# The product of attention and y, per graph of 64 nodes, in the two row halves of TensorE's array

## The chip, the cores and the metric

The kernel runs on the 8 cores of one Trainium2 chip. Each core has its own share of the graphs and nothing is exchanged between cores. The metric is the device time in microseconds of the slowest core.

## What is computed

There are 128 graphs of 64 nodes with 384 features each. One graph attention layer with a residual and a layer norm is applied. Cut to what matters:

```python
relevance = jnp.sum(hi_t * hj_t, axis=-1)            # per pair of nodes of one graph
masked = jnp.where(adj, relevance, NEG)
A = jax.nn.softmax(masked, axis=2)                   # 64 x 64 per graph
aggregated = jnp.einsum('bij,bjd->bid', A, h_syn)
h_syn = jax.nn.relu(aggregated @ gcn_w + gcn_b)
return h_syn @ Wo_w + Wo_b
...
x = _layernorm(x + _L0_gnn_ref(x, adj, ...), axis=-1)
```

The kernel takes the product with `gcn_w` first: y = x @ gcn_w, and then h = relu(A @ y + gcn_b). Everything is float32. Large products are split into high and low parts of a shorter format ("fp32r", `_hi` and `_lo`) and take three matmuls each; the product of attention and y is taken in plain float32.

## The kernel before, in words

A core has 16 graphs, that is 1024 tokens, in two groups (GROUPS, index g) of 512 tokens (TOK). A group is four tiles (TILES, index t) of 128 tokens, and a tile holds two graphs of 64 nodes. The 384 features are three chunks (KC, index c or k) of 128.

Every engine has its program written out by hand, with semaphores between them. TensorE's program (from line 759) goes: products of the weights; z of group 0 (`z_by_rows`); y of group 0 (`y_tile`); relevance of group 0 (`rel_part`, line 837); z of group 1; the first y tile of group 1; **h of group 0** (`h_part(0)`, lines 852 to 873); the other three y tiles of group 1; relevance of group 1; three output tiles of group 0 (`out_tile`, through the helper `product`, lines 763 to 765); the transposes of attention of group 1 (line 851); the fourth output tile; **h of group 1** (`h_part(1)`); the output of group 1 (`out_by_chunk`, lines 895, 896, 900 and 906), first for tiles 0 and 1 together, then for tile 2 and tile 3.

In `h_chunk` one matmul makes 128 features (its weights are `y_sb` of one tile and one chunk, 128 tokens by 128 features) of 128 tokens (its moving operand is a tile of `attnT`, the transposed attention, which holds the two graphs' 64x64 blocks on its diagonal and zeros elsewhere). It writes 128 columns of `col_ps[:, c, :]`, and each chunk c of `col_ps` is one PSUM bank. Each such matmul is plain float32 and appears in the trace as two weight loads and two matmuls.

`relu_part(g)` on ScalarE (line 430) reads chunk c of `col_ps` as soon as it is whole and writes `h_sb`; `h_split(g)` on VectorE makes the high part (line 595) and the low part (line 599) of chunks 0 and 1, while ScalarE makes the high part of the last chunk (line 434). `out_by_chunk` on TensorE starts with the chunk that is first ready. `rel_tile` (line 837) is the one place where the kernel already works per graph: it uses 64 of the array's columns for each of the two graphs of a tile, with all 128 rows.

The rest follows per output tile: VectorE adds the residual (line 625), takes statistics (630, 635, 640), GpSimd takes the power (359) and the shift (364), ScalarE or VectorE normalises (439, 661), and SyncE's queue stores.

Of the kernel before, what the change touches and what calls it, by code (L numbers as in the profile page):

```python
# [12 lines left out]
P = 128  # L13
# [6 lines left out]
def adj_resnorm_kernel(  # L20
# [26 lines left out]
    GROUPS, _, KC, TOK = xT.shape  # L47
    HID = KC * P
    TILES = TOK // P
    NODES = adj.shape[3]  # L50
    DEP = dep.shape[0]
    TYPES = dep.shape[1] - HID
    ACT_NORMS = GROUPS * TILES - 2
    SQUARE = 32
    YW = HID + 2

    ctx = ExitStack()
    with ctx:
# [6 lines left out]
        def sem(name):  # L65
            return ctx.enter_context(nc.semaphore(name))
# [25 lines left out]
        wo_hi = sb("wo_hi", [P, KC, HID], F32R)  # L92
# [11 lines left out]
        y_sb = [sb(f"y_sb{g}", [P, TILES, YW]) for g in range(GROUPS)]  # L104
# [5 lines left out]
        h_hi = [sb(f"h_hi{g}", [P, KC, TOK], F32R) for g in range(GROUPS)]  # L110
# [13 lines left out]
        attnT = sb("attnT", [P, TOK])  # L124
# [33 lines left out]
        col_ps = ps("col_ps", [P, KC, TOK])  # L158
        row_ps = ps("row_ps", [P, TILES, 512])
# [47 lines left out]
        attn_ready = sem("attn_ready")  # L207
        first_attnT_zeroed, first_attnT_ready = sem("first_attnT_zeroed"), sem("first_attnT_ready")
        attnT_done, attnT_ready = sem("attnT_done"), sem("attnT_ready")
        h_done = sem("h_done")  # L210
        relu_done = sem("relu_done")
        h_hi_ready, h_lo_ready = sem("h_hi_ready"), sem("h_lo_ready")
        h_last_hi_ready = sem("h_last_hi_ready")
# [20 lines left out]
        t_rel_done = sem("t_rel_done")  # L234
        t_exp_done = sem("t_exp_done")
        t_attnT_done = sem("t_attnT_done")
        t_h_done = sem("t_h_done")
        t_relu_done = sem("t_relu_done")
        t_out_done = sem("t_out_done")
        t_rstd_ready = sem("t_rstd_ready")  # L240
# [134 lines left out]
        def _(act):  # L375
# [5 lines left out]
            for c in range(KC):  # L381
                o = slice(c * P, (c + 1) * P)
# [34 lines left out]
            def attnT_part(g):  # L417
                act.wait_ge(attnT_done, g)

                act.wait_ge(h_done, KC * g)  # L420
                nc.scalar.activation(attnT[:], att_ps[:].rearrange("p t n -> p (t n)"),
                                     ACT.Identity).then_inc(attnT_ready, 1)

            def relu_part(g):
                for c in range(KC):
                    act.wait_ge(h_done, KC * g + c + 1)
                    if g >= 1:

                        act.wait_ge(h_lo_ready, KC * (g - 1) + c + 1)
                    nc.scalar.activation(h_sb[:, c, :], col_ps[:, c, :], ACT.Relu,  # L430
                                         bias=gcn_b_sb[:, c:c + 1]).then_inc(relu_done, 1)

                act.wait_ge(relu_done, KC * (g + 1))
                nc.scalar.activation(h_hi[g][:, KC - 1, :], h_sb[:, KC - 1, :], ACT.Identity).then_inc(h_last_hi_ready, 1)
# [28 lines left out]
            def part():  # L463
                for g in range(GROUPS):
                    start = T_FRONT + T_GROUP * g
                    act.wait_ge(t_vec, start + T_MASKED)
                    for t in range(TILES):
                        nc.scalar.activation(expd[:, t, :], masked[:, t, :], ACT.Exp, bias=neg_max[:, t:t + 1],
                                             accum_out=exp_sum[:, t:t + 1]).then_inc(t_exp_done, 1)
                    act.wait_ge(t_h_done, g + 1)  # L470
                    for c in range(KC):
                        nc.scalar.activation(h_sb[:, c, :], col_ps[:, c, :], ACT.Relu,
                                             bias=gcn_b_sb[:, c:c + 1]).then_inc(t_relu_done, 1)
                    act.wait_ge(t_vec, start + T_GROUP)
                    for t in range(TILES):
                        nc.scalar.activation(normed[g][:, t, :], res[:, t, :], ACT.Identity, bias=shift[:, t:t + 1],
                                             scale=rstd[:, t:t + 1]).then_inc(t_norm_done, 1)
# [4 lines left out]
        def _(dve):  # L482
# [14 lines left out]
            for e in range(KC):  # L497
                dve.wait_ge(w2_in[e], 16)
                nc.vector.tensor_copy(w2T_hi[:, e, :], w2T_sb[:, e, :]).then_inc(w2_hi_ready, 1)  # L499
                if e == 0:  # L500
                    for c in range(KC):
                        o = slice(c * P, (c + 1) * P)
# [27 lines left out]
            for c in range(KC):  # L530
                o = slice(c * P, (c + 1) * P)
# [57 lines left out]
                nc.vector.tensor_tensor(row_mask[:], row_kept[:], neg_mask[:, g], ALU.add).then_inc(soft_step, 1)  # L589

            def h_split(g):
                for c in range(KC):
                    if c < KC - 1:
                        dve.wait_ge(relu_done, KC * g + c + 1)
                        nc.vector.tensor_copy(h_hi[g][:, c, :], h_sb[:, c, :]).then_inc(h_hi_ready, 1)  # L595
                        dve.wait_ge(h_hi_ready, (KC - 1) * g + c + 1)
                    else:
                        dve.wait_ge(h_last_hi_ready, g + 1)
                    nc.vector.tensor_tensor(h_lo[g][:, c, :], h_sb[:, c, :], h_hi[g][:, c, :].bitcast(F32),
                                            ALU.subtract).then_inc(h_lo_ready, 1)  # L600
# [159 lines left out]
        def _(pe):  # L760
# [30 lines left out]
            for e in range(1, KC):  # L791
                pe.wait_ge(w1_lo_ready, KC + e)
                pe.wait_ge(w2_lo_ready, e + 1)
                for c in range(KC):
                    o = slice(c * P, (c + 1) * P)
                    mm = product(m_ps[:, c, :], w1T_hi[:, e, o], w1T_lo[:, e, o], w2T_hi[:, e, :], w2T_lo[:, e, :],
                                 False, e == KC - 1)
# [53 lines left out]
                    mm = nc.tensor.transpose(att_ps[:, t, :], attn[:, t, :], ident[:])  # L851
                mm.then_inc(attnT_done, 1)

            def h_chunk(g, c):
                for t in range(TILES):
                    o = slice(t * P, (t + 1) * P)
                    mm = nc.tensor.matmul(col_ps[:, c, o], y_sb[g][:, t, c * P:(c + 1) * P], attnT[:, o],  # L857
                                          start=True, stop=True)
                return mm

            def h_part(g):
                if g == 0:
                    pe.wait_ge(first_attnT_ready, 2 * (NODES // SQUARE) ** 2)
                else:
                    pe.wait_ge(attnT_ready, g)
                pe.wait_ge(y_ready, TILES * (g + 1))
                if g == 0:

                    pe.wait_ge(z_ready, KC * GROUPS)
                for c in range(KC):  # L870
                    if g >= 1:
                        pe.wait_ge(relu_done, KC * (g - 1) + c + 1)
                    h_chunk(g, c).then_inc(h_done, 1)

            def out_tile(g, t):
                o = slice(t * P, (t + 1) * P)
# [5 lines left out]

            def out_by_chunk(g, tiles):

                for k in range(KC):
                    if k < KC - 1:
                        pe.wait_ge(h_hi_ready, (KC - 1) * g + k + 1)
                    else:
                        pe.wait_ge(h_last_hi_ready, g + 1)
                    for t in tiles:  # L890
                        if k == 0:

                            pe.wait_ge(res_ready, TILES * (g - 1) + t + 1)
                        o = slice(t * P, (t + 1) * P)
                        nc.tensor.matmul(row_ps[:, t, 0:HID], h_hi[g][:, k, o], wo_hi[:, k, :], start=(k == 0), stop=False)
                        nc.tensor.matmul(row_ps[:, t, 0:HID], h_hi[g][:, k, o], wo_lo[:, k, :], start=False, stop=False)
                        if k == KC - 1:

                            pe.wait_ge(h_lo_ready, KC * (g + 1))
                            nc.tensor.matmul(row_ps[:, t, 0:HID], h_lo[g][:, k, o], wo_hi[:, k, :], start=False,  # L900
                                             stop=True).then_inc(out_done, 1)
                    if k < KC - 1:
                        pe.wait_ge(h_lo_ready, KC * g + k + 1)
                        for t in tiles:
                            o = slice(t * P, (t + 1) * P)
                            nc.tensor.matmul(row_ps[:, t, 0:HID], h_lo[g][:, k, o], wo_hi[:, k, :], start=False, stop=False)
# [32 lines left out]
            def part():  # L939

                pe.wait_ge(t_dep_in, 16)
                for side, weights in enumerate((w1e_emb_sb, t_dep)):
                    for c in range(KC):
                        mm = nc.tensor.matmul(row_ps[:, side, c * TYPES:(c + 1) * TYPES], weights[:, c * P:(c + 1) * P], t_embT,
                                              start=True, stop=True)
                mm.then_inc(t_c_done, 1)
                pe.wait_ge(t_vec, T_C1)
                for c in range(KC):
                    o, n = slice(c * P, (c + 1) * P), slice(c * TYPES, (c + 1) * TYPES)
# [4 lines left out]
                for e in range(KC):  # L954
                    mm = nc.tensor.matmul(row_ps[:, 3, 0:TYPES], ones[:], t_c12[:, e, :], start=(e == 0), stop=(e == KC - 1))
# [3 lines left out]
                for g in range(GROUPS):  # L959
                    if g >= 1:  # L960
                        pe.wait_ge(t_vec, T_TABLE + 2 + 2 * g)
                    for t in range(TILES):
                        o = slice(t * P, (t + 1) * P)
                        for k in range(KC):
                            mm = nc.tensor.matmul(row_ps[:, t, 0:SIDES * TYPES], xT_sb[g][:, k, o],
                                                  t_weights[:, k].rearrange("p s n -> p (s n)"),
                                                  start=(k == 0), stop=(k == KC - 1))
                    mm.then_inc(t_terms_done, 1)
                for g in range(GROUPS):
                    start = T_FRONT + T_GROUP * g  # L970
# [21 lines left out]
                        mm = nc.tensor.transpose(att_ps[:, t, :], attn[:, t, :], ident[:])  # L992
                    mm.then_inc(t_attnT_done, 1)
                    pe.wait_ge(t_vec, start + T_ATTNT)
                    for c in range(KC):
                        mm = h_chunk(g, c)
                    mm.then_inc(t_h_done, 1)
                    pe.wait_ge(t_relu_done, KC * (g + 1))
                    if g >= 1:
                        pe.wait_ge(t_vec, start)  # L1000
# [67 lines left out]
```

## Time and profile before

| | before |
|---|---|
| median of 3 runs | 83.12 us (82.71 to 83.61) |
| span of the profiled execution, slowest core | 80.8 us |
| spans of the 8 cores | 77.5 to 80.8 us |
| TensorE matmuls busy | 61.6 us, 76% |
| TensorE weight loads busy | 56.4 us, 70% |
| VectorE busy | 38.8 us, 48% |
| ScalarE busy | 30.3 us, 37% |
| GpSimd busy | 28.9 us, 36% |
| line 857 (the product that is changed), 48 matmuls | 5.7 us busy |

For the profiled execution the span (first to last instruction of the slowest core) is given and no device time of its own; the median of the runs lies 2.3 us above the span. "Busy" is the union of the spans of an engine's instructions. A matmul's record holds the time in which its results travel through the array as well as the time in which it streams its columns, so records that follow each other overlap, and the rate of the engine is read from the distance of their starts.

### The profile page before, as it was taken

Reading aid. Unit: us, or ns where it says so; the run is one execution under the profiler, and the core shown is the slowest. Engines: PE = TensorE matmul, PEld = TensorE weight load, DVE = VectorE, ACT = ScalarE, POOL = GpSimd, SP = SyncE. Lnnn points to the kernel's source line nnn. Section 1 sums busy time; section 2 is a strip of 40 time slices with the busy share of each in tenths; the row PEclk is TensorE's granted clock in tenths of the full one; section 3 lists DMA queues with packets and bytes.
Section 4 is the critical chain, followed back from the end, with each engine's and each line's share of the span. In section 5 each row is a group of like instructions: output and inputs, shape, how many; then the busy total and the mean of one; then the engine's idle time right before and its main releaser. Section 6 shows DMA issues by size and latency. Waiting matters only on the chain.

```text
span 80.8 us, 1126 instructions; the slowest of 8 cores (77.5 to 80.8 us)
## 1 busy us (share of the span) xinstructions
PE 61.6 (76%) x387; PEld 56.4 (70%) x387; DVE 38.8 (48%) x114; ACT 30.3 (37%) x65; POOL 28.9 (36%) x43
## 2 busy tenths in 40 slices
PE   4966999999999910000999999999999999994000
PEld 4836999877999810000777899998999999993000
DVE  0234359998060047196000001950879779698700
ACT  6003268907953201500003336834070248926200
POOL 5334240490000020007999999200100085056500
PEclk9999999999999999655558999999999999999965
DMA  0989899999983000000000000000000000262550
GB/s 24 219 151 252 286 344 317 297 356 325 367 285 118 27 0 0 0 4 0 0 0 0 0 0 8 0 0 0 0 4 0 0 8 0 78 223 97 197 193 16
DMA packets 4103, 8.48 MB, mean 105 GB/s; under 512 B 573, under 2 KB 2942, under 8 KB 4094
## 3 DMA queue, kind: packets, MB, share of 16 engines
q1 hardware_dynamic: 4094, 8.36, 33.2%
q8 instruction: 5, 0.08, 0.4%
q14 instruction: 4, 0.03, 0.2%
HBM read 6.79 MB, written 1.57 MB: 103 GB/s over the span
## 4 chain that ended last, share of the span: by engine, by line
PE 39%; DMA 20%; issue 15%; SPq 11%; POOL 5%; ACT 2%; DVE 2%; POOLq 1%
DMA xb<-in_xn_dram 20%; PE col_ps L857 7%; PE row_ps L763 5%; PE row_ps L764 5%; PE row_ps L765 5%; PE col_ps L763 4%; PE col_ps L764 4%; PE col_ps L765 3%; PE att_ps L837 2%; ACT normed L439 2%; POOL rstd L359 2%; SPq L278 2%; SPq L280 2%; SPq L277 2%; POOL xT_lo L340 2%
## 5 line engine op out<-in xcount | busy, mean ns | idle before, releaser
L763 PE MATMUL col_ps<-xT_hi,m_hi 128*128 128x512 f32 x9 | 4.7, 517 | 9.6 <-POOL xT_lo L340 9.6
L763 PEld LDWEIGHTS col_ps<-xT_hi,m_hi 128*128 128x128 f32 x9 | 2.2, 239 | 10.6 <-POOL xT_lo L340 10.3
L359 POOL TENSOR_TENSOR rstd<-var_eps,minus_half 128x1 f32<-128x1 f32 x8 | 4.7, 586 | 12.0 <-DVE var_eps L640 12.0
L595 DVE CAST h_hi<-h_sb 128x512 fp32r<-128x512 f32 x4 | 2.3, 580 | 12.9 <-ACT h_sb L430 12.9
L404 ACT ACTIVATE z_sb<-col_ps,w2c 128x512 f32<-128x512 f32 x6 | 3.9, 682 | 12.2 <-PE col_ps L765 12.2
L763 PE MATMUL row_ps<-gcn_hi,xT_hi 128*128 128x386 f32 x24 | 8.2, 343 | 0.0
L764 PE MATMUL row_ps<-gcn_lo,xT_hi 128*128 128x386 f32 x24 | 8.1, 339 | 0.0
L765 PE MATMUL row_ps<-gcn_hi,xT_lo 128*128 128x386 f32 x24 | 8.1, 339 | 0.0
L349 POOL TENSOR_TENSOR xb<-xb,wo_b_sb 128x384 f32<-128x384 f32 x8 | 7.8, 1000 | 0.0
L340 POOL TENSOR_TENSOR xT_lo<-xT_sb,xT_hi 128x512 fp32r<-128x512 f32 x3 | 3.7, 1260 | 7.6 <-issue 7.6
L409 ACT ACTIVATE y_sb<-row_ps 128x386 f32<-128x386 f32 x8 | 3.8, 490 | 5.4 <-PE row_ps L765 5.4
L857 PE MATMUL col_ps<-attnT,y_sb 128*128 128x128 f32 x48 | 5.7, 275 | 0.0
L857 PEld LDWEIGHTS col_ps<-attnT,y_sb 128*128 128x128 f32 x48 | 5.6, 192 | 0.0
L414 ACT ACTIVATE expd<-masked,neg_max 128x64 f32<-128x64 f32 x8 | 2.7, 336 | 7.1 <-DVE neg_max L554 7.1
L625 DVE TENSOR_TENSOR res<-row_ps,xb 128x384 f32<-128x384 f32 x8 | 4.4, 554 | 1.9 <-PE row_ps L765 1.1
L430 ACT ACTIVATE h_sb<-col_ps,gcn_b_sb 128x512 f32<-128x512 f32 x6 | 4.1, 688 | 3.1 <-PE col_ps L857 3.1
L327 POOL TENSOR_TENSOR w2T_lo<-w2T_sb,w2T_hi 128x386 fp32r<-128x386 f32 x3 | 3.0, 1007 | 5.7 <-DVE w2T_hi L499 5.7
L439 ACT ACTIVATE normed<-res,shift,rstd 128x384 f32<-128x384 f32 x6 | 4.0, 702 | 2.5 <-POOL shift L364 2.5
L764 PEld LDWEIGHTS row_ps<-gcn_lo,xT_hi 128*128 128x128 f32 x24 | 4.5, 189 | 0.1
L763 PEld LDWEIGHTS row_ps<-gcn_hi,xT_hi 128*128 128x128 f32 x24 | 4.5, 189 | 0.1
L765 PEld LDWEIGHTS row_ps<-gcn_hi,xT_lo 128*128 128x128 f32 x24 | 4.5, 188 | 0.0
L630 DVE BATCH_NORM_STATS2 stats<-res 128x6 f32<-128x384 f32 x8 | 4.5, 561 | 0.0
(106 smaller groups left out, 155.4 us busy)
## 6 DMA issues: line engine op xcount, KB each, us to landing
xb<-in_xn_dram SPq DMA_DIRECT2D x2, 768.0 KB, 16.7
out_dram<-normed SPq DMA_DIRECT2D x8, 192.0 KB, 2.0
xT_sb<-in_xT_dram SPq DMA_DIRECT2D x3, 256.0 KB, 7.1
xT_sb<-in_xT_dram SPq DMA_DIRECT2D x1, 768.0 KB, 11.5
w2T_sb<-in_w21T_dram SPq DMA_DIRECT2D x3, 192.0 KB, 4.4
w1T_sb<-in_w21T_dram SPq DMA_DIRECT2D x3, 192.0 KB, 5.2
gcn_sb<-in_gcn_w_dram SPq DMA_DIRECT2D x1, 576.0 KB, 8.8
normed<-in_w2n_dram SPq DMA_DIRECT2D x1, 576.0 KB, 10.1
```

The source lines that it names most:

```text
L340: nc.gpsimd.tensor_tensor(xT_lo[1][:, c, :], xT_sb[1][:, c, :], xT_hi[1][:, c, :].bitcast(F32), ALU.subtract).then_inc(x_lo_ready, 1)
L349: nc.gpsimd.tensor_tensor(xb[g][:, t, :], xb[g][:, t, :], wo_b_sb[:], ALU.add).then_inc(xb_ready, 1)
L359: nc.gpsimd.tensor_tensor(rstd[:, t:t + 1], var_eps[:, t:t + 1], minus_half[:, t:t + 1], ALU.pow).then_inc(rstd_ready, 1)
L404: nc.scalar.activation(z_sb[:, c, :], col_ps[:, c, :], ACT.Identity, bias=w2c1[:, c:c + 1]).then_inc(z_ready, 1)
L430: nc.scalar.activation(h_sb[:, c, :], col_ps[:, c, :], ACT.Relu, bias=gcn_b_sb[:, c:c + 1]).then_inc(relu_done, 1)
L439: nc.scalar.activation(normed[g][:, t, :], res[:, t, :], ACT.Identity, bias=shift[:, t:t + 1], scale=rstd[:, t:t + 1]).then_inc(norm_done, 1)
L625: nc.vector.tensor_tensor(res[:, t, :], row_ps[:, t, 0:HID], xb[g][:, t, :], ALU.add).then_inc(res_ready, 1)
L630: nc.vector.bn_stats(stats[:, t, :], res[:, t, :]).then_inc(stats_ready, 1)
L763: nc.tensor.matmul(out_ap, hi_l, hi_r, start=first, stop=False)
L764: nc.tensor.matmul(out_ap, hi_l, lo_r, start=False, stop=False)
L765: return nc.tensor.matmul(out_ap, lo_l, hi_r, start=False, stop=last)
L857: mm = nc.tensor.matmul(col_ps[:, c, o], y_sb[g][:, t, c * P:(c + 1) * P], attnT[:, o], start=True, stop=True)
```

## The change

`h_chunk`, with one matmul for a tile of two graphs, gives way to `h_graph`, with one matmul for one graph. It takes the graph's 64 rows of `y_sb` as weights (64 rows by 128 columns) and the graph's 64 rows and 64 columns of `attnT` as the moving operand. The second graph of a tile lies on partitions 64 to 127 and so in the other row half of the array. A chunk of a group thus takes 8 matmuls of 64 columns for 4 of 128.

`h_both` sets their order in three rounds. In a round the second graph of each tile and the first graph take turns, and they write to different chunks: round 0 writes the first graphs of chunk 0 and the second graphs of chunk 1, round 1 first graphs of chunk 1 and second of chunk 2, round 2 first of chunk 2 and second of chunk 0. Between rounds TensorE waits for its own earlier matmuls, so that the two halves are never in one bank. Chunk 1 is whole after round 1, chunks 0 and 2 after round 2; so `relu_part`, `h_split` and `out_by_chunk` now take the chunks in the order 1, 0, 2.

```diff
+    H_ORDER = (1, 0, 2)
+    H_FIRST, H_SECOND = {1: 2, 0: 1, 2: 3}, {1: 1, 0: 3, 2: 2}
...
             def relu_part(g):
-                for c in range(KC):
-                    act.wait_ge(h_done, KC * g + c + 1)
+                for i, c in enumerate(H_ORDER):
+                    act.wait_ge(h_first_done, KC * g + H_FIRST[c])
+                    act.wait_ge(h_second_done, KC * g + H_SECOND[c])
                     if g >= 1:
 
-                        act.wait_ge(h_lo_ready, KC * (g - 1) + c + 1)
+                        act.wait_ge(h_lo_ready, KC * (g - 1) + i + 1)
...
-            def h_chunk(g, c):
-                for t in range(TILES):
-                    o = slice(t * P, (t + 1) * P)
-                    mm = nc.tensor.matmul(col_ps[:, c, o], y_sb[g][:, t, c * P:(c + 1) * P], attnT[:, o],
-                                          start=True, stop=True)
-                return mm
+            def h_graph(g, t, b, c):
+
+                r, o = slice(b * NODES, (b + 1) * NODES), slice(t * P + b * NODES, t * P + (b + 1) * NODES)
+                return nc.tensor.matmul(col_ps[:, c, o], y_sb[g][r, t, c * P:(c + 1) * P], attnT[r, o], start=True, stop=True)
+
+            def h_both(g, n):
+
+                for c in range(KC):
+                    done = KC * n + c
+                    if c == KC - 1:
+                        pe.wait_ge(h_first_done, KC * n + 1)
+                    for t in range(TILES):
+                        second = h_graph(g, t, 1, (c + 1) % KC)
+                        if t == 0 and c >= 1:
+                            pe.wait_ge(h_second_done, done)
+                        first = h_graph(g, t, 0, c)
+                        if t == TILES - 1:
+                            second.then_inc(h_second_done, 1)
+                            first.then_inc(h_first_done, 1)
...
             def h_part(g):
...
-                for c in range(KC):
-                    if g >= 1:
-                        pe.wait_ge(relu_done, KC * (g - 1) + c + 1)
-                    h_chunk(g, c).then_inc(h_done, 1)
+                if g >= 1:
+                    pe.wait_ge(relu_done, KC * g)
+                h_both(g, g)
...
             def out_by_chunk(g, tiles):
 
-                for k in range(KC):
-                    if k < KC - 1:
-                        pe.wait_ge(h_hi_ready, (KC - 1) * g + k + 1)
+                for i, k in enumerate(H_ORDER):
+                    if i < KC - 1:
+                        pe.wait_ge(h_hi_ready, (KC - 1) * g + i + 1)
```

`h_split` on VectorE changes its order and counts in the same way. A second branch of the program, for inputs with more than one edge type, uses `h_both` too; with these inputs it is not entered.

TensorE's program at h of group 1, before. `attnT` is the moving operand, `y_sb` the weights, and behind each row stand the semaphores that it waits for; the last row is the start of the output of group 1.

```order
L857 MATMUL col_ps<-attnT,y_sb 128x128 [waits relu_done,y_ready,attnT_ready]
L857 MATMUL col_ps<-attnT,y_sb 128x128 x3
L857 MATMUL col_ps<-attnT,y_sb 128x128 [waits relu_done]
L857 MATMUL col_ps<-attnT,y_sb 128x128 x3
L857 MATMUL col_ps<-attnT,y_sb 128x128 [waits relu_done]
L857 MATMUL col_ps<-attnT,y_sb 128x128 x3
L895 MATMUL row_ps<-wo_hi,h_hi 128x384 [waits res_ready,h_hi_ready]
```

And TensorE's program at the same place with the change (its line 861 is the matmul of `h_graph`, line 911 the first of `out_by_chunk`):

```order
L861 MATMUL col_ps<-attnT,y_sb 128x64 [waits relu_done,y_ready,attnT_ready]
L861 MATMUL col_ps<-attnT,y_sb 128x64 x8
L861 MATMUL col_ps<-attnT,y_sb 128x64 [waits h_second_done]
L861 MATMUL col_ps<-attnT,y_sb 128x64 x6
L861 MATMUL col_ps<-attnT,y_sb 128x64 [waits h_first_done]
L861 MATMUL col_ps<-attnT,y_sb 128x64 [waits h_second_done]
L861 MATMUL col_ps<-attnT,y_sb 128x64 x6
L911 MATMUL row_ps<-wo_hi,h_hi 128x384 [waits res_ready,h_hi_ready]
```

Twelve matmuls of 128 columns have become 24 of 64, and three waits of TensorE for its own matmuls stand between them. The first matmul of each round (a second graph) stands ahead of the wait for `h_second_done`, all others of the round behind it.

## Rows read from the trace of the kernel before

**Rows 1.** The page: its first line, and granted clock in 40 slices of the span.

```profile
span 80.8 us, 1126 instructions; the slowest of 8 cores (77.5 to 80.8 us)
...
PEclk9999999999999999655558999999999999999965
```

**Rows 2.** Chain of waits, around h of group 0: start us, us, what.

```profile
48.43 0.17 PE row_ps L765
48.60 2.68 PE col_ps L857 x24
```

**Rows 3.** Chain of waits, around relevance of group 1.

```profile
56.07 1.71 PE att_ps L837 x48
57.78 0.37 PE row_ps L763
```

**Rows 4.** Chain of waits, h of group 1 and the end.

```profile
64.76 2.68 PE col_ps L857 x24
67.43 0.18 PE row_ps L895
...
69.87 0.20 PE row_ps L900
70.09 0.56 DVE res L625
```

**Rows 5.** Groups by form, TensorE: names, rows*columns, shape, count | busy us, mean ns | idle.

```profile
L857 PE MATMUL col_ps<-attnT,y_sb 128*128 128x128 f32 x48 | 5.7, 275 | 0.0
L837 PE MATMUL att_ps<-xT_sb,z_sb 128*64 128x64 f32 x96 | 3.6, 224 | 0.0
...
L857 PEld LDWEIGHTS col_ps<-attnT,y_sb 128*128 128x128 f32 x48 | 5.6, 192 | 0.0
L837 PEld LDWEIGHTS att_ps<-xT_sb,z_sb 128*64 128x64 f32 x96 | 3.3, 137 | 0.5 <-issue 0.5
L790 PEld LDWEIGHTS row_ps<-w2T_lo,w1T_hi 128*128 128x128 f32 x3 | 1.0, 331 | 0.0
L776 PEld LDWEIGHTS att_ps<-w1e_emb_sb,emb 65*128 65x128 f32 x2 | 0.5, 333 | 0.0
```

**Rows 6.** Timeline of TensorE's weight loads at 14.0 us: start us, us, what.

```profile
14.02 0.19 PEld L808 LDWEIGHTS col_ps<-xT_hi,m_hi 128*128 128x128 f32 x1
14.13 0.19 PEld L809 LDWEIGHTS col_ps<-xT_lo,m_hi 128*128 128x128 f32 x1
```

**Rows 7.** Windows, line 837 alone: stretch, length, busy and count of PE and PEld, clock.

```profile
56.30:56.88 0.58, 0.58 (x26) 0.58 (x26) 1.00 0.00 0
```

**Rows 8.** Timeline, into relevance of group 1.

```profile
55.73 0.33 PE L765 MATMUL row_ps<-gcn_hi,xT_lo 128*128 128x386 f32 x1
56.00 0.19 PEld L837 LDWEIGHTS att_ps<-xT_sb,z_sb 128*64 128x64 f32 x2 [0.25 <-issue]
```

**Rows 9.** Timeline, around the end of h of group 1.

```profile
66.60 0.83 PE L857 MATMUL col_ps<-attnT,y_sb 128*128 128x128 f32 x6
67.19 0.42 PE L895 MATMUL row_ps<-wo_hi,h_hi 128*128 128x384 f32 x1
67.47 0.69 ACT L430 ACTIVATE h_sb<-col_ps,gcn_b_sb 128x512 f32<-128x512 f32 x1 [0.21 <-PE col_ps L857]
67.47 0.42 DVE L595 CAST h_hi<-h_sb 128x512 fp32r<-128x512 f32 x1
68.19 0.63 ACT L434 ACTIVATE h_hi<-h_sb 128x512 fp32r<-128x512 f32 x1
68.86 0.69 DVE L599 TENSOR_TENSOR h_lo<-h_sb,h_hi 128x512 fp32r<-128x512 f32 x1 [0.24 <-ACT h_hi L434]
69.61 0.19 PEld L900 LDWEIGHTS row_ps<-wo_hi,h_lo 128*128 128x128 f32 x1
```

**Rows 10.** Timeline, the end of TensorE's work and VectorE's last residual.

```profile
73.36 0.34 PE L900 MATMUL row_ps<-wo_hi,h_lo 128*128 128x384 f32 x1
73.74 0.56 DVE L625 TENSOR_TENSOR res<-row_ps,xb 128x384 f32<-128x384 f32 x1 [0.22 <-PE row_ps L900]
```

More of the change, by code:

```diff
@@ L209, in adj_resnorm_kernel @@
         attnT_done, attnT_ready = sem("attnT_done"), sem("attnT_ready")
-        h_done = sem("h_done")
+        h_first_done, h_second_done = sem("h_first_done"), sem("h_second_done")
         relu_done = sem("relu_done")
@@ L236, in adj_resnorm_kernel @@
         t_attnT_done = sem("t_attnT_done")
-        t_h_done = sem("t_h_done")
         t_relu_done = sem("t_relu_done")
@@ L418, in attnT_part @@
                 act.wait_ge(attnT_done, g)
-                act.wait_ge(h_done, KC * g)
+                act.wait_ge(h_first_done, KC * g)
+                act.wait_ge(h_second_done, KC * g)
                 nc.scalar.activation(attnT[:], att_ps[:].rearrange("p t n -> p (t n)"),
@@ L469, in part @@
                                              accum_out=exp_sum[:, t:t + 1]).then_inc(t_exp_done, 1)
-                    act.wait_ge(t_h_done, g + 1)
+                    act.wait_ge(h_first_done, KC * (GROUPS + g + 1))
+                    act.wait_ge(h_second_done, KC * (GROUPS + g + 1))
                     for c in range(KC):
@@ L591, in h_split @@
             def h_split(g):
-                for c in range(KC):
-                    if c < KC - 1:
-                        dve.wait_ge(relu_done, KC * g + c + 1)
+                for i, c in enumerate(H_ORDER):
+                    if i < KC - 1:
+                        dve.wait_ge(relu_done, KC * g + i + 1)
                         nc.vector.tensor_copy(h_hi[g][:, c, :], h_sb[:, c, :]).then_inc(h_hi_ready, 1)
-                        dve.wait_ge(h_hi_ready, (KC - 1) * g + c + 1)
+                        dve.wait_ge(h_hi_ready, (KC - 1) * g + i + 1)
                     else:
@@ L869, in h_part @@
                     pe.wait_ge(z_ready, KC * GROUPS)
-                for c in range(KC):
-                    if g >= 1:
-                        pe.wait_ge(relu_done, KC * (g - 1) + c + 1)
-                    h_chunk(g, c).then_inc(h_done, 1)
+                if g >= 1:
+                    pe.wait_ge(relu_done, KC * g)
+                h_both(g, g)
             def out_tile(g, t):
@@ L883, in out_by_chunk @@
             def out_by_chunk(g, tiles):
-                for k in range(KC):
-                    if k < KC - 1:
-                        pe.wait_ge(h_hi_ready, (KC - 1) * g + k + 1)
+                for i, k in enumerate(H_ORDER):
+                    if i < KC - 1:
+                        pe.wait_ge(h_hi_ready, (KC - 1) * g + i + 1)
                     else:
@@ L890, in out_by_chunk @@
                     for t in tiles:
-                        if k == 0:
+                        if i == 0:
                             pe.wait_ge(res_ready, TILES * (g - 1) + t + 1)
                         o = slice(t * P, (t + 1) * P)
-                        nc.tensor.matmul(row_ps[:, t, 0:HID], h_hi[g][:, k, o], wo_hi[:, k, :], start=(k == 0), stop=False)
+                        nc.tensor.matmul(row_ps[:, t, 0:HID], h_hi[g][:, k, o], wo_hi[:, k, :], start=(i == 0), stop=False)
                         nc.tensor.matmul(row_ps[:, t, 0:HID], h_hi[g][:, k, o], wo_lo[:, k, :], start=False, stop=False)
-                        if k == KC - 1:
+                        if i == KC - 1:
                             pe.wait_ge(h_lo_ready, KC * (g + 1))
@@ L901, in out_by_chunk @@
                                              stop=True).then_inc(out_done, 1)
-                    if k < KC - 1:
-                        pe.wait_ge(h_lo_ready, KC * g + k + 1)
+                    if i < KC - 1:
+                        pe.wait_ge(h_lo_ready, KC * g + i + 1)
                         for t in tiles:
@@ L994, in part @@
                     pe.wait_ge(t_vec, start + T_ATTNT)
-                    for c in range(KC):
-                        mm = h_chunk(g, c)
-                    mm.then_inc(t_h_done, 1)
+                    h_both(g, GROUPS + g)
                     pe.wait_ge(t_relu_done, KC * (g + 1))
```

## The prediction

> **What bounds the kernel now.** I read the page first, then the chain of waits, then the groups by form, and last the timeline around the two places of line 857. The page gives 80.8 us of span in the profiled execution, and a granted clock at its upper level in nearly all slices, with a few lower ones in the middle [rows 1], which lie ahead of both places of the change. In the chain of waits every piece from h of group 0 (48.60 us [rows 2]) to line 900 at 69.87 us [rows 4] is TensorE's, so what TensorE loses or gains there moves the end by as much. Both places of line 857 lie in it: 24 matmul records and 2.68 us for group 0 [rows 2], the same for group 1 [rows 4]. A record starts every 2.68 / 24 = 0.112 us. Behind group 1 the chain goes on with line 895 at once, and in the end VectorE waits 0.22 us for TensorE's last output tile [rows 10]; the tail behind it (residual, statistics, power, norm, store) only follows. The question is therefore what TensorE's 2.68 us become, and how soon after them the output of group 1 can run.
>
> **Is the product bound by its columns or by its weights?** The groups by form answer. A matmul record that streams a 64-column float32 operand lasts 222 to 224 ns and one of 128 columns 275 ns [rows 5]. The difference, 51 to 53 ns, is what 64 columns of the moving operand cost. A weight load of 64 columns lasts 137 ns and one of 128 columns 192 ns [rows 5], so 64 columns of weights cost 55 ns. Both streams thus take about 107 to 112 ns for 128 columns: before, product and weight load are **balanced** at 0.112 us. That a load of 128 columns holds its path that long is seen where the matmuls don't set the pace: two loads start at 14.02 and 14.13 us, 0.11 us apart, and no two loads of that width stand closer [rows 6]. Nor do fewer rows help: early in the kernel, where all records are longer, a load of 65 rows took 333 ns and one of 128 rows 331 ns [rows 5].
>
> The change halves the moving operand (128 to 64 columns), doubles the number of matmuls, and leaves 128 columns in each load. So in either row half there are 12 matmuls of a group, 24 records, and each still needs its 0.11 us of weight load. If the halves run fully beside each other, a group takes 24 x 0.112 = 2.68 us, exactly as before: **the gain is nothing**.
>
> By the Trainium skill (TensorE: Matmul & The Clock Gate, section on LDWEIGHTS) a load takes its number of columns over 1.2 in nanoseconds, whatever the depth of the contraction. This would be 107 ns here, and by it too the sum stands at no gain; the trace's 55 ns for 64 columns agrees.
>
> **Do two halves run beside each other?** No row shows row halves. The nearest one is relevance, line 837, with two column halves: 48 records in 1.71 us [rows 3], 36 ns each, though one needs 51 to 53 ns of streaming. In a stretch of 0.58 us there are parts of 26 records [rows 7], that is starts every (0.58 + 0.22) / 26 = 0.031 us. Two weight loads that together last 0.19 us, at 137 ns each, overlap too [rows 8]. I take the row halves to run beside each other in the same way. The bounds: fully so (0 us), or one after the other, then 48 loads of 0.112 us are 5.38 us, +2.7 us a group.
>
> **What is added**, for each of the two groups:
>
> 1. *Into and out of the split array.* At relevance the first weight load starts 0.27 us after the previous matmul (55.73 to 56.00) and was idle for 0.25 us [rows 8], where otherwise it starts together with that matmul. Its load is 0.05 us for 64 columns; with 0.11 us for 128, the first product starts at 0.27 + 0.11 = 0.38 us instead of 0.18 us: +0.19 us. On the way out the chain shows 0.37 us for a matmul that takes 0.18 us elsewhere [rows 3]: +0.15 to 0.19 us. The other end of the bound is no cost, if row halves need no emptying of the array.
> 2. *The waits between rounds.* The first graph of round 1 waits until the last second graph of round 0 has left the array: 0.22 us from its start [rows 5], some 0.05 us for the semaphore (ScalarE starts at 67.47 after a run of TensorE that ends at 66.60 + 0.83 = 67.43 [rows 9]; a weight load starts at 69.61 after a low part that is ready at 68.86 + 0.69 = 69.55 [rows 9]), then 0.11 us of load: 0.38 us against 0.11 us without the wait, so 0.27 us. What is queued behind it are all other matmuls of the round, in both halves; only the first second-graph matmul (0.22 us of work) is ahead. At round 2 the first-graph half already lags and hides part of it, which I set at half: 0.13 us. Sum +0.4 us. Bounds: none (the second graph's work and the lag cover it) to twice 0.3 us.
> 3. *Group 0 only:* nothing more. `relu_part`, `h_split` and their new order run beside three y tiles and relevance, some 6.5 us of TensorE (48.60 + 2.68 = 51.28 to 56.07 + 1.71 = 57.78 [rows 2, 3]), and need about 3 us.
>
> So group 0 costs 0.19 + 0.4 + 0.15 = 0.74 us.
>
> 4. *Group 1: the chunks come late.* Before, ScalarE had read two of three chunks when TensorE finished, and line 895 followed at once (64.76 + 2.68 = 67.44 [rows 4]). Now chunk 1 is whole after two thirds and chunks 0 and 2 only at the end. From the last matmul's end (0.15 us behind the point where the next could have started): relu of chunk 0 and of chunk 2, 0.69 us each, the high part 0.63 us, the low part 0.69 us [rows 9], with 0.03 to 0.05 us between them: 2.85 us until tile 0's last weight load may start, so 3.0 us instead of 2.42 us (67.19 to 69.61 [rows 9]): +0.58 us. Since second graphs run up to 0.2 us ahead of first ones, and chunk 0 needs only them at the end, relu can begin that much earlier: +0.38 us. TensorE has 12 other matmuls and more to fill that time, which by themselves put it at +0.3 us. I take **+0.45 us**, between +0.3 and +0.6 us.
>
> Group 1 costs 0.19 + 0.4 + 0.45 = 1.04 us. After tile 0 the work is as before and TensorE-bound, VectorE's wait of 0.22 us grows, so all of it reaches the end.
>
> Sum: 0.74 + 1.04 = +1.8 us on the profiled execution of 80.8 us, thus 82.6 us of span. The median of the runs lies 2.3 us above that span, and I carry this over: 83.12 + 1.8 = **84.9 us**. Of the same case the low end is 0.19 + 0.15 + 0.19 + 0.3 = 0.8 us (83.9), the high end with waits of 0.6 us and a tail of 0.6 us is 2.3 us, with some more for emptying the array 2.9 us (86.0).
>
> **Rivals.**
>
> *The loads don't bind.* In a half of 64 rows the load could be as short as the 64-column product, as with relevance, where a pair of records takes 0.031 x 2 = 0.06 us. Then a group is 24 x 0.058 = 1.4 us, a gain of 1.3 us each. Against it: the columns of the load are unchanged and rows made no difference [rows 5]. The waits stay (0.5 us, as less work covers them), entry and exit 0.34 us, the late chunks 0.55 us since a round is shorter: group 0 gives -1.3 + 0.19 + 0.5 + 0.15 = -0.46 us, group 1 -1.3 + 0.19 + 0.5 + 0.55 = -0.06 us. Sum -0.5 us: **82.6 us**, from 81.9 (waits covered) to 83.2. This is the case on the other side: it turns faster once a load of 64 x 128 takes clearly less than 0.09 us.
>
> The Trainium skill (TensorEngine Tiling (Array Packing), Theoretical Speedup) has up to a factor of two for a contraction of at most 64 rows. Taken at its word the two places would give 2.7 us together, which the terms above reduce to the same 82.6 us; the trace bears the factor out for products that are bound by moving columns, and not for a load as wide as this one.
>
> *The halves take turns.* If loads into the two row halves share one path, so that the change does not do what it says, 48 loads of 0.112 us stand for 24: +2.7 us a group. Waits shrink to about 0.1 us, since both halves lag; with 0.34 and 0.19 us for the array and 0.4 us for the late chunks that is 5.4 + 0.2 + 0.5 + 0.4 = +6.5 us, **89.6 us**. For it: nothing in the trace shows row halves. Against it: two column halves load together [rows 8].
>
> **Chances.** My case 66%, loads don't bind 22%, halves take turns 12%. About 1% (0.83 us) can be told from no change. Faster by over 1% (under 82.3 us) is the better part of the first rival: 10%. Within 1%: the rest of it, 12%, and the low end of my case, 12%: 24%. Slower: 66%. The range 82.6 to 86.0 us leaves out the halves taking turns and the faster half of the first rival, about 2 in 10. My case's own range is 83.9 to 86.0 us.
>
> **What would show it.** With the change, 24 records per half in each place with starts 0.11 us apart in a half and two halves close together show steps one and two; starts 0.06 us apart in a half show the first rival, loads 0.11 us apart over both halves the second. A gap of 0.2 us at entry and exit, and two gaps of 0.1 to 0.3 us in the first-graph half at matmuls 9 and 17, show the waits. The first matmul of the output of group 1 should come 0.3 us behind the last of h, and the weight load of tile 0's last matmul about 3 us behind it, released by VectorE's low part. I am wrong if the 2.68 us become clearly shorter, or if y of group 1 does not start about 0.7 us later relative to h's start.

## The result: 1.8% slower

The changed kernel takes 84.28 us (median of 5 runs, 84.18 to 84.55), the kernel before 82.86 us in the 5 runs that now stand beside it. The ratio is 1.0176, with a 95% interval of 1.0126 to 1.0225, that is 1.0 to 1.9 us. It is slower; whether by more or by less than 2% stays open. The prediction was 84.9 us and slower, with a range of 82.6 to 86.0 us.

Of the page after, the first line, TensorE's busy time and the granted clock:

```profile
span 82.4 us, 1225 instructions; the slowest of 8 cores (78.4 to 82.4 us)
...
PE 64.1 (78%) x435; PEld 57.1 (69%) x435; DVE 38.6 (47%) x114; ACT 30.1 (37%) x65; POOL 28.6 (35%) x43
...
PEclk9999999998888888555558999999999999999855
```

The span is 1.6 us longer than before [rows 1]. The granted clock has more slices at 8 than before, but they and the 5s lie ahead of h of group 0 or behind TensorE's work; TensorE's last load ahead of h of group 0 starts at 48.08 us for 48.09 us before, and from there to its last load the granted clock is 1.00. Line 857 has become line 861, 895 is now 911, 900 is 916. The groups by form, to be held against [rows 5], and the matmuls of line 861 (duration min/median/max in ns, first and last start):

```profile
L861 PE MATMUL col_ps<-attnT,y_sb 64*128 64x64 f32 x96 | 6.4, 278 | 0.0
L861 PEld LDWEIGHTS col_ps<-attnT,y_sb 64*128 64x128 f32 x96 | 6.2, 187 | 0.5 <-issue 0.5
...
L861 PE MATMUL col_ps<-attnT,y_sb x96: 272/272/321, 48.5 to 68.3; 64*128 64x64 f32 x96
```

There are twice as many weight loads (96 for 48), each of 64 rows, and each still lasts 187 ns where one of 128 rows took 192 ns: half of the rows hardly shortened it.

The chain of waits shows h of group 0, to be held against [rows 2]:

```profile
48.42 0.17 PE row_ps L769
48.59 3.14 PE col_ps L861 x48
51.73 0.37 PE row_ps L767
```

The place takes 3.14 us where it took 2.68, and the first matmul behind it, 0.37 us instead of about 0.18, pays for the way out of the split array. At group 1 the timeline shows entry, length and what follows (start us, us, what):

```profile
64.89 0.19 PEld L769 LDWEIGHTS row_ps<-wo_hi,h_lo 128*128 128x128 f32 x1
65.33 3.08 PEld L861 LDWEIGHTS col_ps<-attnT,y_sb 64*128 64x128 f32 x48 [0.25 <-issue]
...
67.63 2.06 ACT L433 ACTIVATE h_sb<-col_ps,gcn_b_sb 128x512 f32<-128x512 f32 x3 [3.17 <-PE col_ps L861]
68.35 0.43 DVE L599 CAST h_hi<-h_sb 128x512 fp32r<-128x512 f32 x1 [1.71 <-ACT h_sb L433]
68.83 0.19 PEld L911 LDWEIGHTS row_ps<-wo_hi,h_hi 128*128 128x128 f32 x1 [0.42 <-DVE h_hi L599]
...
71.08 0.19 PEld L912 LDWEIGHTS row_ps<-wo_lo,h_hi 128*128 128x128 f32 x1
71.25 0.19 PEld L916 LDWEIGHTS row_ps<-wo_hi,h_lo 128*128 128x128 f32 x1
```

The first load of h comes 0.44 us behind the last load ahead of it, with 0.25 us of idle time. The last load of h is over at 68.41 us, and TensorE's loads then stand idle for 0.42 us: the first whole chunk (chunk 1) goes through ScalarE's relu from 67.63 us and VectorE's high part from 68.35 us, and only then can the output start. Before, line 895 followed at once [rows 4].

**Where the time went.** Between the last weight load ahead of h of group 0 and TensorE's last weight load, the traces repeat to 0.1 us or better on all cores whose granted clock is 1.00 there, so I compare kernels by three pieces of it. Each is a difference of starts of weight loads: *h 0*, from the last load ahead of h of group 0 to the first behind; *h 1*, the same for group 1; *output*, from the first to the last load of the output of group 1. The 13.24 us between h 0 and h 1 are the same in every kernel (13.16 to 13.25 us). These are means over the cores whose clock stayed at 1.00: all eight before, with the change, in late and in rows_nb, six in quad, four in g1 and quad_nb, two in g0, nowait and narrow.

| kernel | h 0 | h 1 | output | sum against before |
|---|---|---|---|---|
| before | 2.92 | 2.92 | 6.03 | |
| the change | 3.58 | 3.94 | 6.07 | +1.73 |
| g0: row halves in group 0 alone | 3.58 | 2.92 | 6.03 | +0.66 |
| g1: row halves in group 1 alone | 2.92 | 3.94 | 6.06 to 6.14 | +1.08 |
| late: full array, chunks late | 2.92 | 3.53 | 6.07 | +0.65 |
| nowait: no waits between rounds | 3.26 | 3.72 | 6.07 | +1.18 |
| narrow: 32 moving columns | 3.50 | 3.89 | 6.07 | +1.59 |
| rows_nb: row halves, own banks | 3.26 | 3.26 | 6.00 | +0.67 |
| quad: four quarters, the change's rounds | 2.46 | 3.12 | 6.06 | -0.23 |
| quad_nb: four quarters, own banks | 1.99 | 2.55 | 6.08 | -1.24 |

On the chips on which the experiments ran, most executions had cores at a lower granted clock (0.75 or 0.81 in this part), so the medians of whole kernels (83.3 to 89.6 us) say little, the verdicts rest on this table, the rows shown are of a core at 1.00, and a ratio of whole times is given only where undisturbed executions gave one.

### The profile page after: what moved, and what is told of

The parts are those of the page before. It is cut to its first block, busy times and chain, and to the rows that moved or that the text cites. A ratio compares the mean times of both kernels' runs of the same rounds, so it can differ in the third digit from the quotient of the medians.

```text
span 82.4 us, 1225 instructions; the slowest of 8 cores (78.4 to 82.4 us)
## 1 busy us (share of the span) xinstructions
PE 64.1 (78%) x435; PEld 57.1 (69%) x435; DVE 38.6 (47%) x114; ACT 30.1 (37%) x65; POOL 28.6 (35%) x43
## 4 chain that ended last, share of the span: by engine, by line
PE 40%; issue 17%; DMA 16%; SPq 12%; POOL 5%; ACT 3%; DVE 2%; POOLq 1%
DMA xb<-in_xn_dram 16%; PE col_ps L861 6%; PE row_ps L767 6%; PE row_ps L768 5%; PE row_ps L769 5%; PE col_ps L767 4%; PE col_ps L768 4%; PE col_ps L769 3%; PE att_ps L841 2%; ACT normed L442 2%; POOL rstd L360 2%; SPq L281 2%; SPq L279 2%; SPq L278 2%; POOL xT_lo L341 2%
## 5 line engine op out<-in xcount | busy, mean ns | idle before, releaser
L599 DVE CAST h_hi<-h_sb 128x512 fp32r<-128x512 f32 x4 | 1.7, 424 | 15.3 <-ACT h_sb L433 15.3
L861 PEld LDWEIGHTS col_ps<-attnT,y_sb 64*128 64x128 f32 x96 | 6.2, 187 | 0.5 <-issue 0.5
L861 PE MATMUL col_ps<-attnT,y_sb 64*128 64x64 f32 x96 | 6.4, 278 | 0.0
L768 PE MATMUL col_ps<-xT_lo,m_hi 128*128 128x512 f32 x9 | 4.6, 508 | 0.0
```

The costliest lines, as they stand in the source:

```text
L768: nc.tensor.matmul(out_ap, hi_l, lo_r, start=False, stop=False)
L861: return nc.tensor.matmul(col_ps[:, c, o], y_sb[g][r, t, c * P:(c + 1) * P], attnT[r, o], start=True, stop=True)
```

## The experiments

My theory was: in each row half the weight load of 128 columns sets the pace, the halves run beside each other, and what the change adds is the array's emptying, the waits between rounds, and in group 1 the chunks that come late. The rivals: matmuls in a half are themselves slow; the array can't feed two halves; the cost of group 1 is the array's.

### One group at a time: g0 and g1

```diff
-                h_both(g, g)
+                if g == 0:      # g1: if g == 1
+                    h_both(g, g)
+                else:
+                    for c in range(KC):
+                        h_chunk(g, c).then_inc(h_first_done, 1)
```

> The row halves in group 0 alone; h of group 1 as before. Theory (weight loads set the pace at 0.11 us in each half; array entry 0.19, waits 0.33, exit 0.15 us): h of group 0 takes 0.66 us longer until y of group 1 goes on, the rest is as before: +0.7 us in all, +0.8%. Rival (the cost is in the late chunks, which group 0 hides): no change, within 0.2 us.

> The row halves in group 1 alone; h of group 0 as before. Theory: entry 0.19, waits 0.33, late chunks 0.47 us: +1.0 us, +1.2%, and with the other half of the change the two sum to the whole, 1.65 us by the traces. Rival (the two places share a cost, as a clock that falls for both): the sum of the two is clearly less or more than the whole.

The group that is not changed takes its chunks in the order 0, 1, 2 again. g0: h 0 is 3.58 us as with the change, all else as before: +0.66 us; the ratio of whole times is 1.0066 (1.0003 to 1.0129). g1: +1.08 us. Each place costs what it costs in the whole: 0.66 + 1.08 = 1.74 us for the change's 1.73 us, so no cost is shared between them. Both came out as the theory had them.

### Only the lateness of the chunks: late

The kernel before, with its full-array matmuls; only ScalarE's waits are changed.

```diff
                 for c in range(KC):
-                    act.wait_ge(h_done, KC * g + c + 1)
+                    act.wait_ge(h_done, KC * g + min(c + 2, KC))
```

> The kernel before, full 128-row matmuls, but relu of the first chunk waits for two chunks of h and the other two relus wait for all three, as late as the change makes them. Theory: only h of group 1 is hurt, tile 0's last weight load comes 0.4 to 0.6 us later behind the last load of h: +0.5 us, +0.6%. Rival (TensorE has other matmuls that cover the late chunks, and the cost of group 1 is in the split array): under 0.2 us.

From its timeline at group 1:

```profile
64.29 2.82 PEld L857 LDWEIGHTS col_ps<-attnT,y_sb 128*128 128x128 f32 x24
67.64 0.19 PEld L895 LDWEIGHTS row_ps<-wo_hi,h_hi 128*128 128x128 f32 x1 [0.54 <-DVE h_hi L595]
```

The loads of h take their 2.82 us as before, and then TensorE is idle 0.54 us for the high part of the first chunk. Group 0 does not notice (2.92 us). The cost is +0.65 us, a little over my 0.4 to 0.6. So late chunks alone, without any row half, make a gap of this kind. In the change's group 1 it is the largest single part: what the entry (0.19 us) and the waits (0.32 us) leave of 1.07 us is 0.56 us. The rival falls; rows_nb, below, is the other side of it: row halves with chunks in time have no such gap.

### Without the waits between rounds: nowait

The second graphs' results are written over each other into the bank of `att_ps`, so half of h is missing from the result.

```diff
+                to = att_ps[:].rearrange("p t n -> p (t n)")[:, o] if b == 1 else col_ps[:, c, o]
...
-                    if c == KC - 1:
-                        pe.wait_ge(h_first_done, KC * n + 1)
...
-                        if t == 0 and c >= 1:
-                            pe.wait_ge(h_second_done, done)
```

> The change, but second graphs write to a bank of their own (that of att_ps) over each other, and the waits between rounds are gone; half of h is left out of the result (relu reads old values for the second graphs). Theory: each half runs 24 records at 0.112 us without a gap, so from first to last weight load 2.57 us instead of 2.89 us; against the change -0.33 us a group, against the kernel before +0.34 us for the array in group 0 and 0.19 + 0.3 to 0.5 us in group 1: +0.9 us, +1.1%. Rival (the gaps come from the array, which cannot keep two halves fed, not from the waits): the gaps at records 9 and 17 stay, +1.4 us as with the change.

As the two halves write to tiles of different names, the timeline lists their records singly (`att_ps` is the second graph's half, `col_ps` the first's):

```profile
64.68 0.18 PEld L862 LDWEIGHTS att_ps<-attnT,y_sb 64*128 64x128 f32 x1 [0.25 <-issue]
64.69 0.18 PEld L862 LDWEIGHTS col_ps<-attnT,y_sb 64*128 64x128 f32 x1
64.79 0.19 PEld L862 LDWEIGHTS att_ps<-attnT,y_sb 64*128 64x128 f32 x1
64.80 0.19 PEld L862 LDWEIGHTS col_ps<-attnT,y_sb 64*128 64x128 f32 x1
64.90 0.19 PEld L862 LDWEIGHTS att_ps<-attnT,y_sb 64*128 64x128 f32 x1
64.91 0.19 PEld L862 LDWEIGHTS col_ps<-attnT,y_sb 64*128 64x128 f32 x1
...
67.24 0.19 PEld L862 LDWEIGHTS att_ps<-attnT,y_sb 64*128 64x128 f32 x1
67.25 0.19 PEld L862 LDWEIGHTS col_ps<-attnT,y_sb 64*128 64x128 f32 x1
67.96 0.19 PEld L908 LDWEIGHTS row_ps<-wo_hi,h_hi 128*128 128x128 f32 x1 [0.52 <-DVE h_hi L599]
```

This is the clearest view of the whole matter. The halves start within 0.01 us of each other, and in either half a load follows the one before it by 0.11 us, to the end: 23 steps from 64.68 to 67.24 us are 0.111 us each. Two halves beside each other, each at the full array's pace, and the gaps of the change are gone (h 0: 3.58 to 3.26, -0.32 us). The sum was +1.18 us and not +0.9: in group 1 only 0.22 us of the 0.32 came back, as a shorter round leaves less time for relu and high part, and TensorE's idle time ahead of the output grew from 0.42 to 0.52 us. A wait taken away ahead of another wait gives back less than its length.

### Half of the moving columns: narrow

Half of the nodes are missing from the result.

```diff
+                o = slice(o.start, o.start + NODES // 2)
                 return nc.tensor.matmul(col_ps[:, c, o], y_sb[g][r, t, c * P:(c + 1) * P], attnT[r, o], start=True, stop=True)
```

> The change, but each matmul of h streams 32 columns instead of 64 (half of the nodes left out of the result); the weight loads are the same. Theory (loads of 128 columns set the pace): records in a half still start 0.11 us apart, the place takes as long as with the change, within 0.1 us; matmul records get about 27 ns shorter. Rival (in a row half the matmul itself holds the half 0.11 us, its record being 272 ns where relevance shows 222): starts at 0.06 to 0.08 us, 0.7 us or more gained a group.

```profile
L862 PEld LDWEIGHTS col_ps<-attnT,y_sb x96: 182/188/188, 48.0 to 67.6; 64*128 64x128 f32 x96
L862 PE MATMUL col_ps<-attnT,y_sb x96: 272/273/293, 48.0 to 67.6; 64*128 64x32 f32 x96
...
64.78 3.02 PEld L862 LDWEIGHTS col_ps<-attnT,y_sb 64*128 64x128 f32 x48 [0.25 <-issue]
```

The first two rows are the line's own instructions (duration min/median/max in ns). With half of the columns to stream, the 48 loads of group 1 take 3.02 us instead of 3.08, and a place 0.05 to 0.08 us less. Where loads follow each other, the moving operand thus has no part in the change's time; the load is the limit. What is gained fits the few spots at which TensorE must wait for a matmul's end: two waits in group 1 (0.05 us), two waits and the way out in group 0 (0.08 us), 0.027 us each. The longest records, those of the first matmuls behind a wait, say the same: 293 ns at most for 321 ns with the change. One thing was not as expected: the median record did not get shorter (273 ns for 272), which fits a record that is opened before its weight load is finished and so includes a part of it. The median of the whole kernel, 89.58 us, is not used, for the reason given under the table.

### Row halves in banks of their own: rows_nb

Chunks 0 and 1 use pairs of the four banks of `col_ps` and `att_ps`, chunk 2 the third and fourth bank of `row_ps`. First graphs lie in the first bank of a pair and second graphs in the second, and relu reads both in one instruction. So the order is 0, 1, 2 again and TensorE no longer waits for its own matmuls between chunks. The new banks need some further waits for other engines (ahead of y tile 2, of relevance and of h of group 1, and ahead of its last chunk); the 13.24 us between the places and the rows below show no time lost in them.

```diff
+        def h_ps(c):
+            pair = four_ps[:, 2 * c:2 * c + 2] if c < KC - 1 else row_ps[:, 2:4]
+            return pair[:, :, 0:TOK // 2].rearrange("p b (t n) -> p b t n", n=NODES)
...
+                    for b in (1, 0):
...
+                        mm = nc.tensor.matmul(h_ps(c)[:, b, t, :], y_sb[g][r, t, c * P:(c + 1) * P],
+                                              attnT[r, o], start=True, stop=True)
```

> Row halves as in the change, but first and second graphs in banks of their own (six banks in pairs, relu reads both banks of a pair in one instruction), chunks in the order 0, 1, 2, no wait between chunks; full result. Theory: a group takes 2.68 us as before, and what is left is the array's emptying, 0.34 us in group 0 and 0.19 us in group 1, and relu's wait as before: +0.5 us, +0.6% against before. Rival (the change's cost is mostly the array's): +1.4 us.

```profile
64.35 0.19 PEld L775 LDWEIGHTS row_ps<-wo_hi,h_lo 128*128 128x128 f32 x1
64.79 1.86 PEld L870 LDWEIGHTS four_ps<-attnT,y_sb 64*128 64x128 f32 x32 [0.25 <-issue]
66.57 0.98 PEld L870 LDWEIGHTS row_ps<-attnT,y_sb 64*128 64x128 f32 x16
67.61 0.19 PEld L911 LDWEIGHTS row_ps<-wo_hi,h_hi 128*128 128x128 f32 x1
```

And the same place before:

```profile
64.25 0.19 PEld L765 LDWEIGHTS row_ps<-wo_hi,h_lo 128*128 128x128 f32 x1
64.42 2.82 PEld L857 LDWEIGHTS col_ps<-attnT,y_sb 128*128 128x128 f32 x24
67.16 0.19 PEld L895 LDWEIGHTS row_ps<-wo_hi,h_hi 128*128 128x128 f32 x1
```

Both places now cost 3.26 us against 2.92, +0.34 us each, and the sum is +0.67 us (expected +0.5; I had left out the way out in group 1, which no wait hides any longer). This is the pure price of splitting the array into row halves, and there is no gain in between. By the starts of the loads it is about 0.20 us in and 0.15 us out: the first load comes 0.44 us behind the one ahead instead of 0.17, of which 0.06 us come back at the second load, and the first load behind the place comes 0.25 us behind the last of it instead of 0.11.

### Four quarters of the array: quad and quad_nb

If the load of 128 columns is the limit, loads of 64 columns must help. In quad each matmul of the change is cut into two of 64 weight columns; quad_nb does so with the banks of rows_nb.

```diff
+                        for m in range(2):
+                            w = slice(c * P + m * NODES, c * P + (m + 1) * NODES)
+                            mm = nc.tensor.matmul(h_ps(c)[m * NODES:(m + 1) * NODES, b, t, :], y_sb[g][r, t, w],
+                                                  attnT[r, o], start=True, stop=True)
```

> The change with each matmul cut into two of 64 weight columns, so that four quarters of the array run beside each other, in the change's rounds and with its waits. Theory (64 columns of load take 0.053 us): starts in a quarter 0.058 us apart, a round of 4 tiles 0.47 us; with the waits of 0.3 us that is 1.4 + 0.5 us a group instead of 2.68 + 0.33, so -1.0 us a group against the change, less 0.1 us for chunks that come later still: 82.5 us, -0.4% against before. Rival (TensorE can't issue so many: 96 record pairs in 1.4 us are one each 15 ns, where relevance shows 31 ns): 96 x 0.031 = 3.0 us a group, as slow as the change.

> Four quarters of the array (64 rows by 64 columns), banks in pairs, no waits between chunks, full result. Theory: a group takes 24 x 0.058 = 1.4 us instead of 2.68; group 0 gains 1.3 - 0.34 = 0.95 us, group 1 gains 1.3 - 0.19 and gives back about 0.4 us as relu, high and low part of three chunks take longer than the matmuls: -0.7 us. Sum -1.6 us, -2.0%. Rival (issue of 31 ns a pair): 3.0 us a group, +0.5 to +1 us.

quad_nb, its line 872 and its timeline at group 1:

```profile
L872 PEld LDWEIGHTS four_ps<-attnT,y_sb x128: 129/135/135, 47.4 to 63.5; 64*64 64x64 f32 x128
L872 PE MATMUL four_ps<-attnT,y_sb x128: 218/218/267, 47.4 to 63.6; 64*64 64x64 f32 x128
...
62.61 1.02 PEld L872 LDWEIGHTS four_ps<-attnT,y_sb 64*64 64x64 f32 x64 [0.25 <-issue]
63.54 0.56 PEld L872 LDWEIGHTS row_ps<-attnT,y_sb 64*64 64x64 f32 x32
64.73 0.19 PEld L913 LDWEIGHTS row_ps<-wo_hi,h_hi 128*128 128x128 f32 x1 [0.62 <-DVE h_hi L605]
```

A load is down from 188 to 135 ns, and 96 of them start within 1.36 us, four quarters beside each other at 0.059 us a step. h 0 falls to 1.99 us, 0.93 us under the kernel before (expected 0.95). In group 1 the matmuls gain as much, but 0.62 us of idle time for the high part follow, so it gains 0.36 us, and after the 0.05 us of the output 0.31 us (expected 0.7). The sum is -1.24 us instead of the expected -1.6. quad keeps the change's waits and late chunks and still comes out at -0.23 us in the table; the ratio of whole times, 1.0038 (0.9952 to 1.0123), leaves its sign open. The rival of an issue limit of 31 ns a pair falls with both.

quad_nb was run a second time for its time, with the change beside it:

> The kernel of quad_nb once more, for its time. On four cores the stretch from h of group 0 to TensorE's last weight load was 1.24 us shorter than before, the same on each to 0.04 us. Theory: the whole is shorter by as much: -1.2 us, -1.5%. Rival (the tail behind TensorE takes it back): within 1% of before.

> The change once more, on the same chip as quad_nb2 and with the same runs of the kernel before. Theory: +1.4 to +1.7 us, +1.7 to +2.1%; quad_nb2 is 2.7 to 3 us faster than it.

The stretch came out at 23.84 us in quad_nb2 for 23.86 in quad_nb, and 25.10 before; the change's at 26.82 for 26.83. The times of the whole kernels stay unclear: quad_nb gave a ratio of 0.9925 (0.9748 to 1.0101), and the second run none, its medians being 83.78 us for quad_nb2, 88.84 us for the change and 85.51 us for the kernel before. Nor do the traces settle the rival that the tail takes the gain back: behind TensorE's last load a core still has 7.4 us in the mean before (6.6 to 7.8), 7.9 us in quad_nb and 7.4 us in quad_nb2, on the cores at clock 1.00. That the work up to TensorE's last load is 1.24 us shorter is shown; that the kernel is 1.5% faster is not shown.

## Why the prediction held, and where it did not

- **The load as the limit, the step that decides.** It was read from the spacing of two loads [rows 6] and from load durations [rows 5]. Narrow, nowait and quad_nb each bear it out: 32 moving columns change next to nothing, loads step at 0.111 us, and 64-column loads step at 0.059 us. By the Trainium skill (TensorE: Matmul & The Clock Gate, section on LDWEIGHTS) only the columns of a load count; 187 ns for 64 rows against 192 ns for 128 agree.
- **The balance of columns and loads.** Its figure stands, but half of its reading does not. The 51 to 53 ns for 64 moving columns came from matmul records of lines 857 and 837 [rows 5], which differ in their weight columns as well. The runs show that the length of such a record went with the load: 275 ns with 128 moving columns [rows 5], 272 ns with 64, 273 ns with 32, all with 128 weight columns, and 218 ns with 64 of each. That this gave the right figure was luck. narrow shows it another way: 0.027 us at each wait for 32 columns, from which I estimate 0.107 us for 128, beside 0.111 us for the load. The forecast rests on the load alone and does not need it.
- **The halves run beside each other.** Taken over from relevance's column halves [rows 7, 8]; nowait shows starts 0.01 us apart. The rival in which halves take turns is out.
- **The rival of non-binding loads** is out too for row halves. The Trainium skill (TensorEngine Tiling (Array Packing), Theoretical Speedup) holds out up to a factor of two for a dimension of at most 64. Row halves of 64 rows gave none of it here; a factor of 1.9 came only when the load was halved as well, in quad_nb: its loads start within 1.36 us instead of 2.57 us (rows_nb).
- **In and out of the array.** Said 0.19 and 0.15 us, from [rows 3, 8]; rows_nb shows 0.34 us for both together, twice.
- **The waits.** Said 0.4 us a group, measured 0.32 us (h 0 of the change less that of nowait). The first boundary cost the 0.27 us that were said: in group 1 a load of the first-graph half comes 0.38 us behind the one before it instead of 0.11. The step that was too dear is the second boundary: I set half of 0.27 us, and the lag of the first-graph half left only 0.05 us.
- **The late chunks.** Said +0.45 us; TensorE's last load shows 1.07 - 0.19 - 0.32 = 0.56 us. The mechanism was only half right. I put the critical wait at the low part of the last chunk and expected the first matmul of the output 0.3 us behind the last of h. It came 0.56 us behind it, with TensorE idle for the high part of the *first* chunk, [0.42 <-DVE h_hi L599]. Of the 0.26 us between the two, 0.05 us are the matmul's record (272 ns in a row half, where I had taken 222), by which relu starts later, and 0.08 us are the second boundary, which left TensorE that much less to do meanwhile; for the rest the prediction has no working that could be put right. The whole path, from the start of the last matmul of round 1, is 0.27 us of record, 0.03 us to relu, 0.69 us of relu, 0.03 us, 0.43 us of high part and 0.05 us, 1.50 us in all, and TensorE had 0.95 us of matmuls to cover it. The load of tile 0's last matmul was said to come about 3 us behind the last of h and came 2.97 us behind it, but 0.17 us behind the load ahead of it and without idle time (71.08 and 71.25 us above), so this was no wait's doing.
- **The sum.** +1.78 us said for the trace, +1.73 us found: group 0 0.74 for 0.66, group 1 1.04 for 1.07. The waits were 0.08 us too dear in each group and the late chunks 0.11 us too cheap; that the sum comes so near is in part luck. The whole times say +1.0 to +1.9 us. Part of the distance from 84.9 to 84.28 us is the kernel before, at 82.86 us in these runs for the 83.12 I started from.

## What to carry to other kernels

Before work is packed into part of the array, compare what a matmul streams with what it loads: here halving the moving columns gained nothing, as the load kept its columns and already took as long as the stream. Halve both, and give each row half its own banks so that no wait stands between them. And look at which result is whole when: chunks that were merely finished later cost 0.65 us by themselves (late) in the place where something waits for the first of them.

## What was not expected

- TensorE starts far more than I thought: 96 loads, and a matmul with each, in 1.36 us in quad_nb, one pair each 14 ns. At relevance it had been 31 ns [rows 7], which I had offered as a possible limit of issue in the rival of quad.
- A matmul's record in a row half, 272 ns, did not fall with its columns (273 ns with 32 of them), but did with the load's: 218 ns in quad_nb with 64 columns of load and the same 64 moving columns. In these runs, in which loads set the pace, the length of a matmul's record told of the load.
- Splitting the array cost the same 0.34 us for the pair of switches into halves and into quarters: in quad_nb h 0 is 1.99 us for 24 steps of 0.059 us, 0.57 us over, where the kernel before is 0.24 us over its 2.68 us; and the first load comes with 0.25 us of idle time ahead, as in rows_nb.
